# Order of the feed-forward stage: two GELU pairs ahead of the first tanh, x normalised behind the last pair, DVE's second chain one to two maxima ahead

## The diff under test

Three programs change their order, no operation is added or removed. On ACT the first tanh of a tile stood ahead of GELU pair 0 and stands behind pair 1 and the absolute values of pair 0; the first normalisation of x stood behind pair 12 and stands behind the last absolute values of the tile. On DVE the operations of the second half move: `dve_u` from behind maximum 8 to behind 7, `dve_t1`, `dve_v`, `dve_o` from behind 11, 12, 13 to behind 10, 11, 12. On PE the second `pe_irfft` moves from ahead of group 12 to ahead of group 11.

```diff
@@ pe_fc
-            if i >= 2 and q in (4, 12):
-                pe_irfft(e, 2 * i - 4 + q // 12)
+            if i >= 2 and q in (4, 11):
+                pe_irfft(e, 2 * i - 4 + q // 11)
@@ dve_ffn
-                    if q in (3, 11):
-                        dve_t1(e, n + q // 11)
-                    if q in (4, 12):
-                        dve_v(e, n + q // 12)
-                    if q in (5, 13):
-                        dve_o(e, n + q // 13)
-                    if q == 8:
+                    if q in (3, 10):
+                        dve_t1(e, n + q // 10)
+                    if q in (4, 11):
+                        dve_v(e, n + q // 11)
+                    if q in (5, 12):
+                        dve_o(e, n + q // 12)
+                    if q == 7:
                         dve_u(e, n + 1)
@@ act_ffn
             for q in range(16):
-                if 1 <= i < NT - 1 and q == 0:
-                    act_th(e, 2 * i - 2)
                 if i + 1 < NT:
                     act_gelu(e, i + 1, q)
                     if q >= 1:
                         act_ab(e, i + 1, q - 1)
-                if 1 <= i < NT - 1 and q == 7:
-                    act_th(e, 2 * i - 1)
-                if i + 2 < NT and q == 12:
-                    act_xn(e, 2 * i + 4)
+                if 1 <= i < NT - 1 and q in (1, 7):
+                    act_th(e, 2 * i - 2 + q // 7)
             if i + 1 < NT:
                 act_ab(e, i + 1, 15)
             if i + 2 < NT:
+                act_xn(e, 2 * i + 4)
                 act_xn(e, 2 * i + 5)
```

## The computation

```python
def block_quant(v, m_bits, bk):              # blocks of 32 along K
    amax = max(abs(v_block))
    scale = exp2(floor(log2(amax)) - m_bits)
    return round(v_block / scale) * scale

def lowprec_linear(x, w, b):                 # both operands quantised, m_bits = 3
    return einsum('bsk,nk->bsn', block_quant(x), block_quant(w)) + b

xn = layernorm(x)                            # x: (8, 4096, 1024) f32
s  = fourier_mixer(xn)                       # ends in irfft over chunks of 64 tokens
h  = gelu(lowprec_linear(xn, w_fc, b_fc))    # 1024 -> 4096
g  = silu(lowprec_linear(h, w_proj, b_proj)) # 4096 -> 1024
out = x + s * g
```

## Baseline

| what | before |
|---|---|
| time, median of 3 runs | 1505.72 us (1505.34 to 1521.84) |
| the profiled execution: its own time | 1502.89 us |
| its span, slowest of 8 cores (1488.7 to 1501.3) | 1501.3 us |
| PE busy | 1286.0 us (86%) |
| DVE busy | 1018.6 us (68%) |
| ACT busy | 681.3 us (45%) |
| fc matmuls (L893), busy | 460.0 us |
| projection matmuls (L911), busy | 421.7 us |
| GELU on 128x256 (L1474), mean of one | 484 ns |
| absolute values on 128x512 (L1485), mean of one | 645 ns |
| tanh on 128x1024 (L1497), mean of one | 1024 ns |
| normalising half a tile of x (L1490), mean of one | 1238 ns |
| maximum on 128x512 (L1061), mean of one | 425 ns |

### Its profile

The page is one execution under the profiler, slowest core; times in us unless marked ns, Lnnn a source line. Parts: engine busy times, 40 slices in busy tenths (PEclk is TensorE's granted clock), DMA queues, the critical chain, the costliest instruction groups (busy, mean ns, idle before and its releaser), DMA issues.

```text
span 1501.3 us, 24798 instructions; the slowest of 8 cores (1488.7 to 1501.3 us)
## 1 busy us (share of the span) xinstructions
PE 1286.0 (86%) x8592; PEld 828.5 (55%) x8592; DVE 1018.6 (68%) x1418; ACT 681.3 (45%) x1308; POOL 52.6 (4%) x91
## 2 busy tenths in 40 slices
PE   2879898975454779999999999999999999999976
PEld 1445555542232567757657567566576675665732
DVE  6488767658587347676775775866767757667563
ACT  6455556423554455426446255264363462542600
POOL 3300101000000000000000000000000000000000
PEclk9989999997555989999999999999999999999988
DMA  8975755966584560112121121121211211211202
GB/s 199 218 206 170 201 169 181 180 176 209 198 280 141 163 222 15 52 62 79 34 87 52 54 92 44 58 85 37 77 58 49 92 43 57 85 50 50 71 25 80
DMA packets 49032, 165.21 MB, mean 110 GB/s; under 512 B 6413, under 2 KB 8526, under 8 KB 44814
## 3 DMA queue, kind: packets, MB, share of 16 engines
q1 hardware_dynamic: 37214, 136.11, 27.8%
q0 software_dynamic: 11696, 27.53, 8.8%
HBM read 132.94 MB, written 42.21 MB: 117 GB/s over the span
## 4 chain that ended last, share of the span: by engine, by line
PE 43%; DVE 15%; ACT 11%; DVEq 10%; DMA 9%; issue 9%; ACTq 0%; POOL 0%; another core or an unknown queue 0%; SPq 0%; POOLq 0%
PE psB L911 28%; ACT h_t L1474 6%; PE psA L893 5%; DMA gow<-gwT 3%; DMA hg_s<-Hg 3%; PE psA L752 2%; DVE hq_t L1083 2%; ACT ab_t L1485 2%; DVEq L1118 2%; PE psB L781 2%; DVEq L1113 1%; DVEq L1194 1%; DVE wq L1013 1%; PE psB L928 1%; DVEq L1106 1%
## 5 line engine op out<-in xcount | busy, mean ns | idle before, releaser
L893 PE MATMUL psA<-xqT_t,WfcT 128*128 128x256 bf16 x4096 | 460.0, 274 | 8.3 <-ACT xqT_t L1464 4.9
L893 PEld LDWEIGHTS psA<-xqT_t,WfcT 128*128 128x128 bf16 x4096 | 403.1, 98 | 67.3 <-issue 9.0
L911 PE MATMUL psB<-WpjT,hq_t 128*128 128x512 bf16 x1920 | 421.7, 379 | 8.9 <-DVE th_t L1116 8.8
L911 PEld LDWEIGHTS psB<-WpjT,hq_t 128*128 128x128 bf16 x1920 | 185.8, 98 | 228.8 <-issue 12.4
L1474 ACT ACTIVATE h_t<-psA,bfc_t 128x256 f32<-128x256 f32 x512 | 215.4, 484 | 50.8 <-PE psA L893 44.6
L1061 DVE TENSOR_TENSOR acc_t<-acc_t,ab_t 128x512 bf16<-128x512 bf16 x224 | 95.3, 425 | 151.7 <-ACT ab_t L1485 134.5
L1083 DVE TENSOR_TENSOR hq_t<-h_t,rsb_t 128x2048 int16<-128x2048 f32 x64 | 146.6, 2291 | 74.8 <-PE psB L911 72.4
L1485 ACT ACTIVATE ab_t<-h_t 128x512 bf16<-128x512 f32 x256 | 163.6, 645 | 5.3 <-DVE acc_t L1061 5.3
L1497 ACT ACTIVATE th_t<-psB 128x1024 f32<-128x1024 f32 x32 | 32.8, 1024 | 229.7 <-DVE psB L1099 216.9
L1490 ACT ACTIVATE xa_t<-xa_t,nmr_t,rstd_t 128x1024 f32<-128x1024 f32 x32 | 39.6, 1238 | 153.8 <-DMA xa_t<-x 153.8
L1464 ACT CAST xqT_t<-psA 128x512 bf16<-128x512 f32 x56 | 30.1, 589 | 123.3 <-PE psA L873 123.3
(11 more groups left out here) (148 smaller groups left out, 1336.5 us busy)
## 6 DMA issues: line engine op xcount, KB each, us to landing
xt<-x SPq DMA_DIRECT2D x32, 512.0 KB, 7.4
wst<-wfcP SPq DMA_DIRECT2D x16, 1024.0 KB, 9.6
wst<-wpjP SPq DMA_DIRECT2D x16, 1024.0 KB, 6.7
xa_t<-x SPq DMA_DIRECT2D x32, 512.0 KB, 4.1
x_t<-x SPq DMA_DIRECT2D x32, 512.0 KB, 3.8
out<-x_t SPq DMA_DIRECT2D x32, 512.0 KB, 2.6
wfc_s<-wq SPq DMA_DIRECT2D x16, 512.0 KB, 8.4
wpj_s<-wq SPq DMA_DIRECT2D x16, 512.0 KB, 6.3
```

Source lines behind the costliest of these rows:

```text
L893: last = e.matmul(psA.ap()[:, 512 * (q % 4) + TT * r: 512 * (q % 4) + TT * r + TT], WfcT.ap()[:, 1024 * t + 128 * s:1024 * t + 128 * s + 128],
L911: last = e.matmul(bankB(2 * a + nh), hq_t.ap()[:, TT * t + 128 * a:TT * t + 128 * a + 128], wp4[:, 8 * nh:8 * nh + 8, t, :], start=(t == 0 ...
```

## Forecast, written ahead of the run

TensorE was taken to bound the kernel where the change acts; ending the projection's wait wins about 9 us, the other two gaps stay: 1505.7 minus 9 is about 1497 us, 8 times in 10 between 1488 and 1506.

## Timing with the edit

Faster: a run takes 0.7% less time than it did.

| what | before | after |
|---|---|---|
| time, median of 16 runs each | 1505.74 us | 1497.11 us |
| ratio of the times, 95% interval | | 0.993 (0.9914 to 0.9946) |
| span of the profiled execution, slowest core | 1501.3 us | 1493.7 us |
| one tile of the feed-forward stage | 59.51 us | 58.78 us |
| first to last `dve_y`, slowest core | 875.1 us | 865.2 us |

The account below looks back on a forecast made before the run.

Parts of the forecast that it names:

- The third gap: TensorE's idle time ahead of the projection, waiting for DVE's v of the second half (8.1 us over the stage), should go.
- The term for the projection's wait: At the projection, ending the wait for v wins 0.6 to 0.68 us in each of 14 tiles, 8.4 to 9.5 us.
- The first gap: Ahead of the first irfft (6.2 us over the stage): stays, since the first u neither gains nor loses more than 0.1 us.
- The second gap: Ahead of the second irfft: 0.51 us remains roughly, the irfft about 1.8 us earlier, u about 1.2, ACT some 0.3 ahead.
- way to the other side: At the second irfft: u doesn't come earlier, the irfft idles 1.8 us more in 14 tiles, 25 us, less 9: 1522 us.
- The ceiling: TensorE's three gaps in the changed stage, together 21.8 us or 1.4% of the time, are all an order can win.
- The quantising of x: Normalising behind the last pair delays quantising by a few tenths; the second transpose of x had over 3 us in hand.
- The sum: Whole kernel: 1505.7 minus 9 is about 1497 us.

## Looking back

### Why the prediction was right, and where its terms were off

**The main cause.** The kernel became 0.7% faster (1505.74 to 1497.11 us) because TensorE's projection no longer waits for DVE's v of the second half, the last read of psB before the projection overwrites it: 0.68 us in each tile before, none after, when v ends 1.72 us ahead. The idle time ahead of the projection's matmuls on the page fell from 8.9 us to 0.0. The experiments bear it out: with DVE's second chain and the second irfft alone moved forward the wait was gone; with the normalising alone moved it shrank (from 0.67 to 0.13 us between the fc row and the projection's); and with the tanh alone moved all 8.1 us of it stayed.

**The third gap goes.** The prediction counted three gaps of TensorE in a tile, ahead of the first irfft, the second irfft and the projection, and expected the third alone to go, since v would end a microsecond or two before the last fc group. It went; v ended at 996.50 us, the projection started at 998.22 us and the last fc group is drawn to 998.38 us. The prediction named two reasons, v behind an earlier maximum and the normalising out of the way of the last GELU pairs, and did not tell them apart. The first was enough by itself: with the second chain alone moved the kernel took 1500.04 us, and v was 1.73 us early with the normalising in its old place. The second brings most of it by itself: with the normalising alone moved the kernel took 1498.97 us and a tile lost 0.58 us, while some 0.3 us of the wait stayed. The normalising mattered because ACT did it between two GELU pairs. These are the rows of the kernel before:

```profile
996.49 1.24 ACT L1490 ACTIVATE xa_t<-xa_t,nmr_t,rstd_t 128x1024 f32<-128x1024 f32 x1
...
997.62 0.83 ACT L1474 ACTIVATE h_t<-psA,bfc_t 128x256 f32<-128x256 f32 x2
```

The GELU pair behind it followed without idle time, 2.38 us behind the pair ahead of it; with the normalising moved it was 1.74 us. The Trainium skill, "PSUM — Partial Sum Buffer", section "Engine vs sequencer instructions", says that ScalarE's queue is strictly first in, first out; the trace agrees, since the GELU pair behind 1.24 us of normalising started 0.64 us later than without it.

**The size of that gap.** The term for the projection's wait was 0.60 to 0.68 us a tile and 8.4 to 9.5 us in all. It was mis-sized on the low side: a tile lost 0.73 us although the gap ahead of the second irfft grew by 0.10 us, so ending the projection's wait was worth about 0.83 us (0.73 + 0.10). With the second chain alone moved it comes to the same: a tile lost 0.34 us and the weight load of the second irfft idled 0.49 us more. The missing 0.16 us shows in the timeline: before, the last fc group ended at 1000.33 us and the projection started at 1001.00; after, the projection's first matmul starts at 998.22 us and the last fc group is drawn to 989.49 + 8.89 = 998.38 us. Without a wait the two overlap by 0.16 us; a listed wait leaves that overlap out. The Trainium skill, "Perfetto Trace Analysis", section "Tensor Engine Instruction (MATMUL, LD_WEIGHTS)", says that the profiler estimates a matmul's end and does not observe it; the overlap of 0.16 us between two rows of one engine agrees. Gap and overlap together are 0.84 us, and 0.84 - 0.10 = 0.74 us is the measured tile.

**The first gap stays.** The prediction was right here: the gap ahead of the first irfft is 0.52 us before and after. The list of waits before booked it to the GELU, but the prediction took it for a wait for u of the first half, DVE's (tanh + 1) * y. The trace after proves the point: GELU pair 0 now ends some 5 us before the irfft (970.03 + 0.84 = 970.87 against 975.63 us), and the irfft still waits 0.52 us, starting 0.14 us behind the end of u. The chain ahead of it (projection's end, the last quantising of h, y, tanh, u) was not touched: the tanh starts 1.37 us behind y's start, as it did before (1034.69 - 1033.32).

**The second gap remains roughly.** The prediction expected the gap ahead of the second irfft to stay at about 0.51 us; it grew to 0.61. The irfft was put one group earlier, 1.74 us (14.13 us for eight groups of fc matmuls before, 12.39 us for seven after). Its u came forward by 1.65 us (it now starts 987.70 - 975.63 = 12.07 us behind the first irfft, 991.39 - 977.67 = 13.72 us before). The prediction had 1.5 us for u and 1.8 for the group. But the gap was there to be won, which the prediction did not see: with the irfft left where it was and the tanh and the normalising moved, the gap fell to 0.10 us, and the kernel took 1492.94 us, a tile of 58.54 us instead of 58.78. So one of the three moves, the earlier second chain, made the change smaller. The prediction's way to the other side (1522 us) was that this u would not come forward at all and the irfft would idle 1.8 us more. With the second chain alone moved, u did come forward, by 1.26 us, the irfft's weight load idled 1.25 us in place of 0.76, and the kernel was still 0.42% faster than before.

**The ceiling.** The prediction took 21.8 us, the three gaps together, for all that an order of work can win. That sum is too low: its rows cover 13 of the 14 tiles, and a listed wait leaves out the 0.16 us of overlap. With 14 tiles and 0.16 us added to each of 0.52, 0.51 and 0.68 us, an estimate from the same rows is some 31 us.

**The quantising of x.** A few tenths of delay were forecast; behind the projection's start it is 0.95 us (the reduction starts 3.42 us behind it, 2.47 us before), mostly because the projection itself now starts sooner: measured from y of the tile, the reduction starts 0.20 us later (29.87 us in place of 29.67) and the projection 0.75 us sooner. It costs nothing: of the 3.48 us that the second half of x had in hand ahead of its transposition, 2.59 are left.

**The sum.** Forecast were 9 us and 1497 us. The tiles give 14 times 0.73, 10.2 us, the stage 9.9 us, the medians 8.6 us. The mechanism at the projection was right; that the median met the forecast to 0.1 us is in part luck, because two errors ran against each other: the projection's term was 0.16 us or more a tile too small, and the 0.10 us lost at the second irfft were put at nothing.

### What to carry to other kernels

When several engines hand small steps to one another, list each wait of the engine that bounds the stage and count it once: two moves that shorten the same wait don't add up, and the second may bring little more than its price. Here the normalising alone brought 0.58 us a tile and the second chain alone 0.34 us, by the same wait of the projection. On top of the two moves on ACT, pulling the second irfft and its chain forward won 0.27 us at the projection and cost 0.51 us at the irfft. Before a consumer is pulled forward, compare the two distances: the irfft moved by 1.74 us there, and its producer u by only 1.24 us (from 983.23 - 969.92 = 13.31 us behind the first irfft to 12.07).

### What the runs showed of the hardware

An ended wait on TensorE was worth more than its row said: 0.68 us were listed, about 0.84 us came back, since the first matmul behind the wait had not overlapped with the row before it, and without a wait it did, by 0.16 us as drawn. The weight load's idle time shows it from the other side: ahead of an irfft that waits 0.5 us it stands 0.77 us, and ahead of a projection that doesn't wait none is listed.

A wait that has left the list need not be over. With the tanh alone moved, no wait is listed ahead of the second irfft, yet it starts 0.14 us behind its u, as it does when it waits, and its weight load still idles 0.35 us. With the normalising alone moved, the same holds for the projection (0.28 us behind v, its weight load 0.39 us idle). The distance from the producer's end to the consumer's start tells the two cases apart; for gaps this small the step from tile to tile is the better measure of what was won.
